# Gated attention in a decoder of twelve sublayers: key-value products of two heads in separate columns, states of 64 columns

**Profiler page.** How to read it: one execution, slowest core, us unless ns; L and a number is a source line. 1 busy time by engine, 2 the same in 40 slices (tenths; PEclk the granted TensorE clock), 3 DMA queues, 4 the chain that set the end, 5 groups by cost and what they waited for, 6 DMA issues and landing times. The chain is left out here.

```text
span 2687.8 us, 36609 instructions
## 1 busy us (share of the span) xinstructions
PE 2408.5 (90%) x14277; PEld 1684.7 (63%) x14277; DVE 1423.6 (53%) x2475; ACT 945.1 (35%) x1801; POOL 495.3 (18%) x422
## 2 busy tenths in 40 slices
PE   6987778789999799889999998789998899999888
PEld 4665655333337778756667667656776577777764
DVE  8996979388853511155655654641010555465543
ACT  4453657336672132243432341312111322122132
POOL 3342320220111144210100011122221311000010
PEclk8998989879999799999999999789999999999989
DMA  3003200264420166423221320312330300000000
GB/s 116 1 1 103 70 32 1 45 163 64 73 46 14 60 234 228 152 80 101 84 83 45 89 67 9 127 34 102 106 102 25 102 13 18 13 19 12 1 34 32
DMA packets 77661, 181.48 MB, mean 68 GB/s; under 512 B 16935, under 2 KB 41129, under 8 KB 71946
## 3 DMA queue, kind: packets, MB, share of 16 engines
q1 hardware_dynamic: 64596, 126.74, 16.7%
q0 software_dynamic: 10368, 50.01, 5.5%
q10 hardware_dynamic: 2542, 2.62, 0.3%
HBM read 149.51 MB, written 25.43 MB: 65 GB/s over the span
## 5 line engine op out<-in xcount | busy, mean ns | idle before, releaser
L1660 PE MATMUL L_ffn_h_ps<-L_ffn_xgT,L_ffn_w 128*128 128x512 f32 (+2 forms) x992 | 229.0, 386 | 3.4 <-DVE L_ffn_xgT L1743 1.4
L1672 PE MATMUL L_ffn_y_ps<-L_ffn_w,L_ffn_h 128*128 128x256 f32 x1008 | 222.5, 380 | 4.8 <-issue 3.9
L1718 ACT ACTIVATE L_ffn_h<-L_ffn_h_ps,L_ffn_w 128x640 f32<-128x640 f32 (+2 forms) x184 | 101.5, 552 | 344.2 <-PE L_ffn_h_ps L1660 342.5
L1672 PEld LDWEIGHTS L_ffn_y_ps<-L_ffn_w,L_ffn_h 128*128 128x128 f32 x1008 | 189.7, 190 | 33.1 <-issue 8.3
L1660 PEld LDWEIGHTS L_ffn_h_ps<-L_ffn_xgT,L_ffn_w 128*128 128x128 f32 x992 | 152.3, 190 | 79.4 <-issue 63.1
L542 DVE TENSOR_REDUCE L_attn_neg<-L_attn_Y 128x1 f32<-128x512 f32 (+3 forms) x304 | 179.8, 653 | 30.3 <-PE L_attn_Y L416 30.1
L512 ACT ACTIVATE L_attn_room<-L_attn_Y 128x1024 f32<-128x1024 f32 (+1 forms) x192 | 145.8, 812 | 61.8 <-PE L_attn_Y L466 61.4
L1752 DVE TENSOR_TENSOR L_ffn_yg<-L_ffn_y_ps,L_ffn_w 128x256 f32<-128x256 f32 x63 | 26.7, 424 | 223.5 <-PE L_ffn_y_ps L1672 223.5
L1743 DVE COPY L_ffn_xgT<-L_ffn_t_ps 128x256 f32<-128x256 f32 x63 | 24.5, 420 | 207.9 <-PE L_ffn_t_ps L1647 207.9
L416 PE MATMUL L_attn_Y<-L_attn_K,L_attn_Q 104*128 104x512 bf16 (+3 forms) x384 | 111.4, 357 | 14.0 <-DVE L_attn_neg L542 12.2
L1793 POOL DMA_INDIRECT token_outputs<-L_ffn_yg,puts x63 | 61.8, 982 | 320.6 <-DVE L_ffn_yg L1752 320.6
(11 more groups left out here) (589 smaller groups left out, 5076.3 us busy)
## 6 DMA issues: line engine op xcount, KB each, us to landing
L_ffn_w<-in_L_ffn_w SPq DMA_DIRECT2D x8, 2180.0 KB, 9.0
L_attn_bc<-decays SPq DMA_DIRECT2D x32, 512.0 KB, 6.2
L_attn_bp<-decays SPq DMA_DIRECT2D x32, 256.0 KB, 7.0
L_attn_Q<-L_attn_q_parts SPq DMA_DIRECT2D x48, 128.0 KB, 4.5
L_attn_K<-L_attn_k_parts SPq DMA_DIRECT2D x48, 128.0 KB, 6.4
L_attn_first_w<-in_L_attn_w SPq DMA_DIRECT2D x8, 640.0 KB, 4.0
L_attn_w<-in_L_attn_w SPq DMA_DIRECT2D x8, 640.0 KB, 4.0
L_attn_v_all<-zero SPq DMA_DIRECT2D x1, 4096.0 KB, 21.4
```

The source lines that it names most:

```text
L1660: ins = nc.tensor.matmul(h_ps[f % 2][:, lo // CW, 0:hi - lo], w1[g % NB][:, kt, f * P:(f + 1) * P], xgT[u][:, kt, lo:hi], start=kt == 0, s ...
L1672: ins = nc.tensor.matmul(y_ps[k % 2][:], h[:, f, t * P:(t + 1) * P], w2[g % NB][:, f, :], start=f == 0, stop=f == FT - 1)
L1718: nc.scalar.activation(h[:, f, 0:n], h_ps[f % 2][:].rearrange("p c n -> p (c n)")[:, 0:n], func, bias=b1[g % NB][:, f:f + 1]).then_inc(sem ...
```

**Starting point.**

| | us |
|---|---|
| median of 3 runs | 2692.53 (2684.27 to 2694.2) |
| the profiled execution, its own time | 2689.54 |
| its span in the trace | 2687.8 |
| TensorE busy, whole span | 2408.5 (90%) |
| VectorE busy, whole span | 1423.6 (53%) |
| steady turns of the stage, 1220 to 1360 us: TensorE busy | 137.80 of 140.00, granted clock 1.00 |
| the same stretch: VectorE busy | 86.99 |
| the same stretch: ScalarE busy | 54.82 |

**Reference program.**

```python
def _gla_scan(q, k, v, g):
    # s_t = exp(g_t) * s_{t-1} + k_t^T v_t ; o_t = q_t s_t
    def step(s, inp):
        qi, ki, vi, gi = inp
        s = jnp.exp(gi)[:, :, None, None] * s + ki[..., :, None] * vi[..., None, :]
        o = jnp.einsum('bhk,bhkv->bhv', qi, s)
        return (s, o)
    ...
log_decay = -jax.nn.softplus(x @ Wd.T + bd)
gate = jax.nn.sigmoid((x @ Wg.T).reshape(b, s, H, DH))
out = _gla_scan(q, k * gate, v, log_decay)
out = out * rsqrt(mean(out * out, -1) + eps) * norm_w
out = out * jax.nn.sigmoid(x @ Wog.T)
return out @ Wo.T
```

**Patch.** The kv product of a chunk is done for each head by itself, 64 by 64, the heads in the two halves of the array's columns and of PSUM's partitions. The states keep 64 columns instead of 128; the buffer `kv`, the mask and VectorE's masking product go, and the state steps read the products from PSUM, whose buffer is released by the last step. In `out`, the state product of a chunk becomes two of 64 rows by 64 columns, in two quadrants of the array, and the score products of chunk 0 come first.

```diff
-        kv = m.sb("kv", [P, CH - 1, P])
-        st = m.sb("st", [P, CH, P])
+        st = m.sb("st", [P, CH, DL])
...
                         for c in range(CH - 1):
-                            ins = nc.tensor.matmul(chunks(x)[:, c, :], kd[:, c, :], va[:, c, :], start=True, stop=True)
+                            for j in range(2):
+                                hj = slice(DL * j, DL * j + DL)
+                                ins = nc.tensor.matmul(x[hj, c * DL:(c + 1) * DL], kd[:, c, hj], va[:, c, hj], start=True, stop=True)
...
-                        pe.wait_ge(stated, n + 1)
+                        pe.wait_ge(read["kv"], n + 1)
...
+                        for j in range(2):
+                            hj = slice(DL * j, DL * j + DL)
+                            nc.tensor.matmul(chunks(x)[hj, 0, :], va[:, 0, hj], bc[par][j][:, 0, :], start=True, stop=False,
+                                             skip_group_check=True)
                         for c in range(1, CH):
-                            nc.tensor.matmul(chunks(x)[:, c, :], st[:, c, :], qd[par][:, c * P:(c + 1) * P],
-                                             start=c in (1, CH // 2), stop=False, skip_group_check=True)
-                        for c in range(CH):
+                            for j in range(2):
+                                hj = slice(DL * j, DL * j + DL)
+                                nc.tensor.matmul(chunks(x)[hj, c, :], st[hj, c, :], qd[par][hj, c * P:(c + 1) * P],
+                                                 start=c == CH // 2, stop=False, skip_group_check=True)
+                        for c in range(1, CH):
...
-                    V.tensor_tensor(kv[:], chunks(X[BUF["kv"]])[:, 0:CH - 1, :], over(same[:], CH - 1), ALU.mult).then_inc(read["kv"], 1)
+                    kv = X[BUF["kv"]]
                     past(dve, mm["out"], n)
                     for c in range(1, CH):
...
-                        ins = V.scalar_tensor_tensor(st[:, c, :], st[:, c - 1, :], bp[par][:, c * P - 1:c * P], kv[:, c - 1, :], ALU.mult, ALU.add)
-                        ins.then_inc(st_step if c < CH - 1 else stated, 1)
+                        ins = V.scalar_tensor_tensor(st[:, c, :], st[:, c - 1, :], bp[par][:, c * P - 1:c * P], kv[:, (c - 1) * DL:c * DL],
+                                                     ALU.mult, ALU.add)
+                        ins.then_inc(st_step if c < CH - 1 else read["kv"], 1)
```

More of the change, by code:

```diff
@@ L2261, in gated_linear_attention_stage @@
         extra = m.sb("extra", [P, NP])
-        same = m.sb("same", [P, P])
         tri = m.sb("tri", [P, P])
@@ L2293, in gated_linear_attention_stage @@
         q_copied, bp_exp, d_exp = m.sem("q_copied"), m.sem("bp_exp"), m.sem("d_exp")
-        ct_copied, d_less, d_cut, stated, st_step = m.sem("ct_copied"), m.sem("d_less"), m.sem("d_cut"), m.sem("stated"), m.sem("st_step")
+        ct_copied, d_less, d_cut, st_step = m.sem("ct_copied"), m.sem("d_less"), m.sem("d_cut"), m.sem("st_step")
         squared, sq_added, sum_mm, mean_read, inverted = m.sem("squared"), m.sem("sq_added"), m.sem("sum_mm"), m.sem("mean_read"), m.sem("inverted")
@@ L2309, in weights @@
                              A[f"{name}_w"][bass.ds(hp, 1), :, :].rearrange("o p n -> p (o n)")).then_inc(w_loaded[par], 16)
-            for dst, src in ((extra[:], A[f"{name}_extra"]), (same[:], A["same64"]), (tri[:], A["tri_add"]),
+            for dst, src in ((extra[:], A[f"{name}_extra"]), (tri[:], A["tri_add"]),
                              (wo[:], A[f"{name}_wo"].rearrange("h p n -> p h n"))):
@@ L2498, in _ @@
                                      ALU.mult, ALU.add).then_inc(summed, 1)
-            dve.wait_ge(loaded, 64)
+            dve.wait_ge(loaded, 48)
             V.tensor_tensor(wo[:], wo[:], along(extra[:], D), ALU.mult).then_inc(wo_normed, 1)
@@ L2516, in turn @@
                     dve.wait_ge(mm["kv"], n + 1)
-                    V.tensor_tensor(kv[:], chunks(X[BUF["kv"]])[:, 0:CH - 1, :], over(same[:], CH - 1), ALU.mult).then_inc(read["kv"], 1)
+                    kv = X[BUF["kv"]]
                     past(dve, mm["out"], n)
                     for c in range(1, CH):
-                        if c == 1:
-                            dve.wait_ge(read["kv"], n + 1)
-                        else:
+                        if c > 1:
                             dve.wait_ge(st_step, n * (CH - 2) + c - 1)
-                        ins = V.scalar_tensor_tensor(st[:, c, :], st[:, c - 1, :], bp[par][:, c * P - 1:c * P], kv[:, c - 1, :], ALU.mult, ALU.add)
-                        ins.then_inc(st_step if c < CH - 1 else stated, 1)
+                        ins = V.scalar_tensor_tensor(st[:, c, :], st[:, c - 1, :], bp[par][:, c * P - 1:c * P], kv[:, (c - 1) * DL:c * DL],
+                                                     ALU.mult, ALU.add)
+                        ins.then_inc(st_step if c < CH - 1 else read["kv"], 1)
                 foremost = isinstance(n, int) and n == -1
@@ L3743, in more_arrays @@
         a[l + "unused"] = (free + P + p_[:, None] + P * np.arange(groups)).astype(f)
-    a["same64"] = (p_[:, None] // DL == p_ // DL).astype(f)
     a["tri_mul"] = (p_[:, None] <= p_).astype(f)
```

**Effect.** The kernel needs nearly the same time, 0.27% less.

| | before | after |
|---|---|---|
| median of 12 runs each, us | 2694.16 (2684.27 to 2703.5) | 2689.1 (2682.24 to 2693.26) |
| ratio after/before | | 0.9973, 95% interval 0.9961 to 0.9984 |
| TensorE busy in 1220 to 1360 us | 137.80 of 140.00 | 137.80 of 140.00 |
| VectorE busy there | 86.99 | 79.58 |
| steady turn, from key-value product to key-value product | 26.09 us | 25.76 us |

The account below looks back on a forecast made before the run. TensorE was taken to bound the steady turns: 0.75 us per turn times 16 is 12.0, plus about 1.5 in the last turn, sum 13.5, so about 2679. Predicted 2680 us for imperfect pairing, range 2669 to 2692.

Parts of the forecast that it names:

- the sign: Whole kernel: faster by over 0.5% given 0.46, within 0.5% 0.49, slower 0.05.
- TensorE sets the pace: Sixteen turns of gated attention: TensorE busy 137.80 of 140.00 us, VectorE 86.99, so TensorE's own time counts.
- The key-value products were to lose 0.75 us per turn: Each turn: 14 instructions of 128 columns, 1.67 us, become 28 of 64 at 33 ns, 0.92 us.
- The state products in quadrants: Each turn: 14 instructions, 1.65 us, become 28 of half rows and columns at 59 ns, again 1.65 us.
- 59 ns per instruction: Out products already pairing heads: 32 instructions of 128 columns take 1.90 us, 59 ns each; one alone takes 119.
- 1.5 us were forecast for the states: Last turn: masking product's 1.08 us goes, seven state steps lose perhaps 0.07 us each, together about 1.5 us.
- The key-value buffer, held until the last state step: Buffer held until the last state, but its next writer comes 6.9 us after, behind two projections.
- The strongest way to slower: Quadrants apart in rows and columns do not overlap: state products 3.30 us, kernel about 2705 us; slower had chance 0.05.

**Why the prediction had the sign and missed half the size.**

The forecast was 13.5 us faster, 2680 us; measured were 7.3 us by the ratio of the runs (0.9973, 0.9961 to 0.9984), 2689.1 us. The main cause of the outcome is two things on TensorE, which take a steady turn from 26.09 to 25.76 us: the key-value products of two heads side by side take 0.97 us per turn where they took 1.67, and three more changes of the array's tiling per turn, 0.10 to 0.15 us each where they show, give back 0.37 of those 0.70.

- That TensorE sets the pace was right for the steady turns. It is busy 137.80 of 140.00 us there in both kernels and waits only for ScalarE, 2.2 us in both, while VectorE fell from 86.99 to 79.58 with no effect. With the key-value products alone put back on the full array, two state steps per chunk and still no masking product, a turn took 26.36 us and the kernel was slower than before (ratio 1.002, 1.0005 to 1.0035).
- The key-value products were to lose 0.75 us per turn. Their own run lost 0.70, so that term was nearly right; the run behind it starts its work 0.10 late, which the forecast left out.
- The state products in quadrants were to be "no change". This step failed. Taken alone they do overlap, 28 instructions in 1.67 us, 60 ns each, where a full-array one takes 118; but the forecast priced instructions and no passage between shapes. Key-value products 128 by 64, projections 128 by 128, scores of chunk 0 128 by 64, states 64 by 64, scores again 128 by 64: a turn changes the tiling 7 times where it changed 4 times. The out products grew from 3.55 to 3.72 us and the unchanged projections from 10.30 to 10.50. Alternating state and score products chunk by chunk, the same instructions with 12 more changes, made the turn 1.79 us longer, 0.149 per change. Putting all scores ahead of the states, one change fewer, made it 0.15 shorter.
- Hints of this price lay in the rows of before: 32 score products took 1.90 us there, and 32 times the 54 ns that the runs give for one instruction are 1.73. The forecast put the whole run into 59 ns per instruction, and so spread a fixed cost over its length.
- For the last turn, where nothing hides the states, 1.5 us were forecast for the states, and the sum counted 0.75 for its key-value products as well. Up to the product of the squares' sum 15.26 became 13.68, 1.58 us: the state steps went from 352 to 281 ns, the masking product's 1.08 us are gone. The shorter key-value products gave nothing there, since VectorE was still busy with the scores when they ended (until 1617.6 us in the kernel before, against 1616.9). And in the profiles even the 1.58 went: the squares' sum behind it took 3.44 us at a granted clock of 0.50 in place of 1.81 at 1.00, which the forecast did not have.
- The key-value buffer, held until the last state step, stopped nothing: no wait for it shows in the steady turns, as forecast.
- The strongest way to slower, quadrants that run one after another, did not come: that would have been 3.30 us for the state products, not 1.67.

The Trainium skill, "TensorEngine Tiling (Array Packing)", section "Key Properties", says that changing the tiling mode, not merely the tile, drains TensorE, and that different tiles can work in parallel. The traces fit both: 0.10 to 0.15 us for each change, and 60 against 118 ns for the quadrants. Whether the 0.15 us are the draining of the array or the first weights that can't be loaded under the run before was not separated.

**What to carry to other kernels.**

When a matrix product is cut into heads side by side, count two things per turn: the columns saved, and how often the array changes its tiling on the way through the jobs. Here 0.15 us per change equalled nearly three of the paired instructions of 128 columns (54 ns each), so jobs of one shape belong next to each other. A cut that saves no columns costs TensorE its changes: with the state products alone back on the full array its jobs took about 0.27 us less per turn. That turn still came out at 25.76 us, because VectorE then needed two state steps per chunk, 4.22 us in place of 2.17. And an engine with slack has only so much, counted ahead of the job that waits for it: in the changed kernel the decayed queries (VectorE's scaled copy of the queries) were ready 2.08 us before TensorE needed their PSUM buffer, and 2 us more of state steps with TensorE 0.27 us earlier used that up.

**What the runs showed of the hardware.**

A state step of VectorE on 64 partitions takes as long as on 128: 14 steps of 64 by 64 took 4.22 us, 7 steps of 128 by 64 took 2.17. The price of a change between half columns and quadrants was steady, 0.149 us each when there were 12 more and 0.15 when there was one fewer; between half columns and the full array 0.10 us showed ahead of the projections and as much behind them. The product of the squares' sum, 16 instructions behind a wait of 3.55 us, took 1.81 us at a granted clock of 1.00 and 3.44 at 0.50.
